# Two transformer layers with a routed mixture on one core: both borders of the mixture rebuilt, and the routing's arithmetic cut into six parts

## The diff under test

First border: the rounding of the ternary weights leaves stage a, which keeps only their scales. Rows 0 to 11 and then 12 to 14 are normalised inside stage a; the way through memory of the last batch, row 15, moves to the start of stage m, beside the turns and logits of the other groups. The router's constants and the first four weight pieces are loaded earlier. Logits go over the groups in the order 0, 1, 2, 3, the shared expert in the order 2, 3, 0, 1.

Routing: counting matmuls run after the third chunk's projections instead of the fourth's, and the arithmetic that stood behind chunks 1, 2 and 3 is now in six parts behind chunks 2 to 7.

Second border: the first context batch is loaded in stage m, and its keys and values are projected before the gathered rows are there; the first batch has a program of its own that uses two more PSUM banks. The wait for the last stored results moves to GpSimd. Six instead of four weight pieces are split during the expert tiles, into buffers that are free by then. The ternary weights are loaded, scaled, clamped and placed one piece at a time in steps 2 to 13 of stage c.

```diff
--- before.py
+++ after.py
...
                 if ready(b - 2):
                     load_factor(b - 2)
-                if ready(b - 1):
+                if ready(b - 1) and b < B:
                     store_out(b - 1)
                 if ready(b + 3):
...
                         wait(sp, s["pool_set"], 14)
                     rows = shared["rows_dram"][b * ZERO_TILES * P:(b + 1) * ZERO_TILES * P, :]
                     sp.dma_start(rows.rearrange("(t p) d -> p t d", p=P),
                                  zeros[:].unsqueeze(1).broadcast_to([P, ZERO_TILES, D])).then_inc(shared["zeroed"], 16)
-                if ready(b - 1):
+                if ready(b - 1) and b < B:
                     store_factor(b - 1)
-
-            for j in range(M_STAGES):
-                sp.dma_start(shared["stage"][:, W_COLS * j:W_COLS * (j + 1)], shared["mix_dram"][j]).then_inc(shared["mix_staged"][j], 16)
+                if b == 2:
+                    for n in ("router", "upper", "rank", "tile_rank"):
+                        sp.dma_start(mix[n], mix[n + "_dram"]).then_inc(shared["mix_in"], 16)
+                j = b - (B - M_STAGES)
+                if 0 <= j < M_STAGES:
...
+            def aggregate_out(first, end):
+                for n in range(first, end):
+                    last = nc.vector.bn_aggr(mix["mv"][:, n, :], shared["stats"][:, n, :])
+                last.then_inc(s["aggr_done"], 1)
+
+            def normalise_out(first, end):
+                wait(dve, s["root_done"], 2 if end <= EARLY_ROWS else 4)
+                for n in range(first, end):
+                    nc.vector.tensor_scalar(mix["xn"][:, n, :], xres[:, n, :], mix["mv"][:, n, 0:1], mix["rstd"][:, n:n + 1],
+                                            ALU.subtract, ALU.mult)
+
...
-            def round_bit_weights(i):
-                w = bit_f[:, i, :]
-                if i == 2:
-                    wait(dve, s["bit_chain"], 3)
-                    nc.vector.tensor_scalar(w, w, bit_scale[:, i:i + 1], ROUND, ALU.mult, ALU.add).then_inc(s["bit_scaled"], 1)
-                wait(dve, s["bit_scaled"], i + 1)
-                nc.vector.tensor_scalar(w, w, ROUND + 1, ROUND - 1, ALU.min, ALU.max).then_inc(s["bit_chain"], 1)
-                if i == 2:
-                    wait(dve, s["bit_chain"], 6)
-                    nc.vector.tensor_scalar(shared["bit_w"][i][:], w, ROUND, None, ALU.subtract)
 
...
                 if b == B - 1:
-                    for i in range(3):
-                        round_bit_weights(i)
+                    normalise_out(0, EARLY_ROWS)
+                if b == B:
+                    wait(dve, s["aggr_done"], 3)
+                    aggregate_out(EARLY_ROWS, B - 1)
+                    normalise_out(EARLY_ROWS, B - 1)
 
...
+            def root_out(first, end, step):
+                wait(pool, s["aggr_done"], 2 * step + 2)
+                settle()
+                nc.gpsimd.tensor_scalar(mix["rstd"][:, first:end], mix["mv"][:, first:end, 1], LN_EPS, 1.0,
+                                        ALU.add, ALU.mult).then_inc(s["root_done"], 1)
+                wait(pool, s["root_done"], 2 * step + 1)
+                settle()
+                nc.gpsimd.tensor_tensor(mix["rstd"][:, first:end], mix["rstd"][:, first:end], mix["half_neg"][:, first:end],
+                                        ALU.pow).then_inc(s["root_done"], 1)
+
...
+def early_weight(shared, part, j):
+
+    if j < 4:
+        return shared["early_" + part][:, 1024 * j:1024 * (j + 1)]
+    whole = shared["x_" + part + "1"] if j == 4 else shared["h_" + part]
+    return whole[:].rearrange("p k t -> p (k t)")
+
...
+    shared["y_stored"] = y_stored
+    ORDER = 0, 1, 2, 3, 0, 1
+    SHARED_ORDER = 2, 3, 0, 1
     TOTAL = SHARED_CHUNKS * GROUPS_OF_TILES
     chunk_of = lambda m: (m // SHARED_CHUNKS, m % SHARED_CHUNKS)
     ready = lambda i: 0 <= i < ROW_TILES
...
 
         @block.sync
         def _(sp):
-            for dst, src in ((router_sb[:], router), (upper_sb[:], upper), (rank_sb[:], rank), (tile_sb[:], tile_rank)):
-                sp.dma_start(dst, src).then_inc(s["in0"], 16)
+            uses = 16 * (B // 2)
+            sp.wait_ge(last_of["out_done_sem"], B)
+            sp.dma_start(last_of["out_dram"].rearrange("u p t -> p u t"), last_of["heads_out"][:]).then_inc(last_of["out_stored_sem"], 16)
+            sp.wait_ge(last_of["out_stored_sem"], uses)
+            src = last_of["out_dram"]
+            for name, rows in (("total", bass.AP(src.tensor, src.offset + HD0 * D, [[16 * D, HEADS0], [32, HD0], [1, 32]])),
+                               ("val", bass.AP(src.tensor, src.offset, [[16 * D, HEADS0], [D, HD0], [1, D]]))):
+                sp.dma_start(last_of[name][:], rows).then_inc(last_of[name + "_in_sem"], 16)
...
             logits(3)
             for m in range(TOTAL):
                 up(m)
-                if m == 3:
+                if m == 2:
                     count()
...
-            def normalise(i):
-                wait(dve, s["rstd_done"], 2)
-                for t in range(3):
-                    b = TILES * ORDER[i] + t
-                    nc.vector.tensor_scalar(xn[:, b, :], xres[:, b, :], mv[:, b, 0:1], rstd[:, b:b + 1],
-                                            ALU.subtract, ALU.mult).then_inc(s["xn_v"], 1)
...
+            def block_runs():
                 dve.wait_ge(s["lg_ready"], 5)
-                counted = misc[0][:, 0:2 * P].rearrange("p (k b e) -> p k b e", k=2, e=EXPERTS)
...
+            def expert_starts():
                 chain("blocks", nc.vector.tensor_scalar(ends[0][:, PAD:], runs[0][:, PAD + B - 1, :], 1.0 / P, 0.5 - 1.0 / 256,
...
+            def places():
+                place, row = runs[1][:, PAD:, :], runs[0][:, PAD:, :]
                 chain("bases", nc.vector.tensor_tensor(place, runs[0][:, PAD - 1:PAD - 1 + B, :],
...
             split_weights(0)
+            dve.wait_ge(last_of["total_in_sem"], 16 * (B // 2))
+            nc.vector.reciprocal(last_of["inv"][:], last_of["total"][:]).then_inc(s["last_chain"], 1)
+            dve.wait_ge(s["last_chain"], 1)
+            nc.vector.scalar_tensor_tensor(last_of["factor"][:], last_of["inv"][:], gates[:, 0:1], last_of["mask_out"][:, B - 1, :],
+                                           ALU.mult, ALU.mult).then_inc(s["last_chain"], 1)
             split_low(2)
+            split_weights(1)
+            dve.wait_ge(s["last_chain"], 4)
+            nc.vector.bn_stats(stats[:, B - 1, :], xres[:, B - 1, :]).then_inc(s["last_chain"], 1)
+            dve.wait_ge(s["last_chain"], 5)
+            nc.vector.bn_aggr(mv[:, B - 1, :], stats[:, B - 1, :]).then_inc(s["last_chain"], 1)
+            dve.wait_ge(s["last_chain"], 8)
+            nc.vector.tensor_scalar(xn[:, B - 1, :], xres[:, B - 1, :], mv[:, B - 1, 0:1], rstd[:, B - 1:B],
+                                    ALU.subtract, ALU.mult).then_inc(s["xn_v"], 1)
             split_low(3)
-            split_weights(1)
             choose()
             choose_two()
             for m in range(TOTAL):
...
+                if m == 2:
+                    block_runs()
+                if m == 3:
+                    expert_starts()
+                if m == 4:
+                    places()
+                if m == 5:
+                    owners()
+                if m == 6:
+                    picked_weights()
+                if m == 7:
                     shares()
-                if m == 2:
-                    places()
-                if m == 3:
-                    owners()
                 n, j = chunk_of(m)
...
             settle()
-            nc.gpsimd.tensor_tensor(rstd[:], rstd[:], half_neg[:], ALU.pow).then_inc(s["rstd_done"], 1)
-            pool.wait_ge(s["rstd_done"], 2)
+            nc.gpsimd.tensor_tensor(xres[:, B - 1, :], xres[:, B - 1, :], last_of["weighed"][:], ALU.add).then_inc(s["last_chain"], 1)
+            pool.wait_ge(s["last_chain"], 6)
             settle()
-            for i in range(4):
-                b = TILES * ORDER[i] + 3
-                nc.gpsimd.tensor_scalar(xn[:, b, :], xres[:, b, :], mv[:, b, 0:1], rstd[:, b:b + 1],
-                                        ALU.subtract, ALU.mult).then_inc(s["xn_p"], 1)
-            pool.wait_ge(s["xn_p"], 5)
-            pool.wait_ge(s["xn_v"], 12)
+            nc.gpsimd.tensor_scalar(rstd[:, one], mv[:, one, 1], LN_EPS, 1.0, ALU.add, ALU.mult).then_inc(s["last_chain"], 1)
+            pool.wait_ge(s["last_chain"], 7)
+            settle()
+            nc.gpsimd.tensor_tensor(rstd[:, one], rstd[:, one], half_neg[:, one], ALU.pow).then_inc(s["last_chain"], 1)
+            pool.wait_ge(s["xn_v"], 1)
             pool.wait_ge(s["route"], ROUTE["index"])
             pool.wait_ge(shared["zeroed"], 16 * ZERO_PIECES)
             settle()
...
+    def pj_of(a, c):
+
+        return sc[c - 4] if a.is_number(0) and c >= 4 else pj[c % 2]
...
+            def both(b):
+                step(b)
+                load_bits(b)
```

(142 more changed lines are left out.)

331 lines of the change are left out of this document (188 added, 143 removed).

## What the kernel has to compute

```python
def _moe_forward(...):
    shared = jnp.einsum('ti,hi->th', jax.nn.silu(x @ sh_gate_w.T) * (x @ sh_up_w.T), sh_down_w)
    logits = x @ router_weight.T
    probs = jax.nn.softmax(logits.astype(jnp.float32), axis=-1)
    top_v, top_i = jax.lax.top_k(probs, TOP_K)                 # 2 of 8 experts
    top_v = top_v / top_v.sum(axis=-1, keepdims=True)
    combine = (jax.nn.one_hot(top_i, E, dtype=top_v.dtype) * top_v[..., None]).sum(axis=1)
    for e in range(E):
        gu = x @ gate_up_proj[e].T
        gate, up = (gu[:, :I_MOE], gu[:, I_MOE:])
        cur = jax.nn.silu(gate) * up @ down_proj[e].T
        out = out + cur * combine[:, e:e + 1]
    return out + jax.nn.sigmoid(x @ shared_gate_w.T) * shared

# second attention: 16 query heads, 4 key and value heads, root-mean-square norms on q and k
q = rms_norm((hidden_states @ Wq).reshape(B, S, N_HEADS, HEAD_DIM), q_norm_w)
k = rms_norm((encoder_hidden_states @ Wk).reshape(B, S_enc, N_KV_HEADS, HEAD_DIM), k_norm_w)

# feed-forward: the weights are rounded to -1, 0, 1 by the mean of their absolute values
scale = 1.0 / jnp.clip(jnp.mean(jnp.abs(w)), EPS)
q = jnp.round(jnp.clip(w * scale, -1.0, 1.0)) / scale
```

## Where the time went without the edit

| what | value |
|---|---|
| median of three runs | 1101.52 us |
| the profiled execution's own time | 1102.94 us |
| its span, first to last instruction | 1101.1 us |
| TensorE busy (matmul) | 939.5 us, 85% |
| VectorE busy | 769.4 us, 70% |
| ScalarE busy | 554.2 us, 50% |
| GpSimd busy | 352.6 us, 32% |
| mean granted TensorE clock | 0.944 |

### Its profile

How to read it: one execution, slowest core, us unless ns; L and a number is a source line. 1 busy time by engine, 2 the same in 40 slices (tenths; PEclk the granted TensorE clock), 3 DMA queues, 4 the chain that set the end, 5 groups by cost and what they waited for, 6 DMA issues and landing times. The chain is left out here.

```text
span 1101.1 us, 20697 instructions
## 1 busy us (share of the span) xinstructions
PE 939.5 (85%) x6663; PEld 731.8 (66%) x6670; DVE 769.4 (70%) x1428; ACT 554.2 (50%) x1067; POOL 352.6 (32%) x487
## 2 busy tenths in 40 slices
PE   2799999986397988999458999999999999985775
PEld 1555555553386877999336888888888888873454
DVE  5788888862466433655347888888888888775886
ACT  1178887776133421566234544544444454443675
POOL 3002221111307500000333444444455444432771
PEclk9999999997578998999768999999999999997999
DMA  3344454421225420354220000000000000000001
GB/s 119 113 156 160 155 171 159 157 67 41 85 58 167 129 77 1 107 159 126 91 77 1 6 17 19 23 15 15 14 14 15 14 14 0 1 1 0 16 29 34
DMA packets 61484, 72.17 MB, mean 66 GB/s; under 512 B 10963, under 2 KB 51876, under 8 KB 61412
## 3 DMA queue, kind: packets, MB, share of 16 engines
q1 hardware_dynamic: 58340, 62.85, 17.9%
q0 software_dynamic: 3072, 8.39, 2.5%
HBM read 37.21 MB, written 21.10 MB: 53 GB/s over the span
## 5 line engine op out<-in xcount | busy, mean ns | idle before, releaser
L493 ACT ACTIVATE a_probs<-a_p 128x512 f32<-128x512 f32 x256 | 140.1, 595 | 56.2 <-PE a_p L301 54.1
L388 DVE TENSOR_REDUCE a_mx<-a_p 128x4 f32<-128x1024 f32 x128 | 153.1, 1218 | 14.7 <-PE a_p L279 14.6
L301 PE MATMUL a_p<-a_stack 32*128 32x256 f32 x512 | 92.7, 329 | 15.8 <-ACT a_probs L493 12.4
L301 PEld LDWEIGHTS a_p<-a_stack 32*128 32x128 f32 x512 | 60.6, 185 | 62.1 <-ACT a_probs L493 43.4
L1668 ACT ACTIVATE c_sq<-c_pj 128x512 f32<-128x512 f32 x80 | 47.8, 597 | 104.8 <-PE c_pj L1349 104.8
L1419 PE MATMUL c_out<-c_late_hi,c_o_hi 128*128 128x256 f32 x256 | 86.9, 340 | 1.7 <-DVE c_o_lo L1560 1.7
L1770 POOL TENSOR_TENSOR c_rms<-c_ms,c_half_neg 128x4 f32<-128x4 f32 x80 | 81.8, 1023 | 12.2 <-POOL c_ms L1767 0.4
L1796 POOL DMA_INDIRECT c_gathered<-results_dram,index x32 | 31.9, 998 | 163.7 <-DVE c_half_neg L1633 156.0
L1775 POOL TENSOR_TENSOR c_probs<-c_probs,c_inv 128x512 f32<-128x512 f32 x64 | 66.3, 1036 | 44.5 <-DVE c_inv L1555 44.5
L1767 POOL TENSOR_SCALAR c_ms<-c_ssq 128x4 f32<-128x4 f32 x80 | 16.3, 204 | 183.9 <-DVE c_ssq L1522 183.8
L279 PE MATMUL a_p<-a_stack 31*128 31x256 f32 x512 | 67.2, 346 | 6.9 <-DVE a_mx L388 4.1
(11 more groups left out here) (293 smaller groups left out, 2720.7 us busy)
## 6 DMA issues: line engine op xcount, KB each, us to landing
a_stack<-a_split SPq DMA_DIRECT2D x48, 256.0 KB
stage<-in_mix_w_dram SPq DMA_DIRECT2D x19, 384.0 KB, 3.3
stage<-in_att_w_dram SPq DMA_DIRECT2D x10, 512.0 KB, 3.6
rows_dram<-a_zeros SPq DMA_DIRECT2D x13, 384.0 KB, 4.0
m_xn<-rows_dram SPq DMA_DIRECT2D x39, 128.0 KB, 2.2
results_dram<-m_xn SPq DMA_DIRECT2D x39, 128.0 KB, 1.7
a_out_dram<-a_heads_out SPq DMA_DIRECT2D x16, 256.0 KB, 2.4
a_bit_f<-in_bit_w_dram SPq DMA_DIRECT2D x12, 256.0 KB, 3.6
```

The source lines that it names most:

```text
L301: last = nc.tensor.matmul(p2[k % 2][:, c * D:(c + 1) * D], stacks[n % SLOTS][rows, g, 1, c * P:(c + 1) * P], stacks[n % SLOTS][rows, g, 0, ...
L388: nc.vector.tensor_reduce(out, p1[pair][:].rearrange("p (i c s) -> p i c s", i=2, c=2), AX.X, ALU.max, negate=True).then_inc(s["max_done"], 1)
L493: nc.scalar.activation(probs[g % 2][:, j, :, :].rearrange("p c t -> p (c t)"), p2[k % 2][:], ACT.Exp).then_inc(s["exp_done"], 1)
```

## Expected

The prediction took the tensor engine's waits for chains on other engines and queues, in three stretches, to bound the end. Its terms, 17 + 6 + 21 - 3 = 41 us saved, gave 1060 us, range 1048 to 1072.

## Timing with the edit

The edit saved 3.3% of the run time.

The changed kernel takes 1064.67 us (median of four runs, 1064.16 to 1067.74) against 1101.99 us for the kernel before, measured four times: a ratio of 0.9667, with a 95% interval of 0.9639 to 0.9696, or 37.3 us less. The forecast was 1060 us with a range of 1048 to 1072. The profiled execution spans 1063.1 us; TensorE is busy for 935.2 us of it, nearly as long as before (939.5 us), so waiting was removed and not work, and its mean granted clock rose from 0.944 to 0.958.

A forecast was written before the change was run, and what follows sets the result against it.

The forecast's parts named there:

- First border: Between first attention and first shared chunk: last row's product at about 280.5, chunk at 293, about 17 us earlier.
- The rounding in front of the factor: At the first border: rounding leaves from ahead of the last batch's product, which moves from 281.06 to about 280.5.
- Routing: Shared chunks: six need about 24 us instead of 29.8, arithmetic fitting VectorE's idle time of about 2 us; 6 us saved.
- Second border: Before second batch's query projection: context, keys and values go ahead of the gather; projection at about 568, 21 us saved.
- Given back: Losses of 3 us: two more pieces split during the experts (1 us), three small operations in 12 attention steps (2 us).
- The way to the other side: Attention loop: rounding delays softmax or projections over 3.5 us in each of 12 steps, ending near 1104 us; slower 0.02.

## Review

### Why the prediction was right, and where a term was off

**The cause of the outcome.** The kernel became 37.3 us faster (1101.99 to 1064.67 us), mainly because at both borders of the mixture the work that does not depend on the last arriving row was taken out from behind it. From the attention's last product to the first shared chunk it was 44.3 us and is 24.9 us, which is 19.4 us; from the last expert result to the second batch's first query projection it was 60.0 us and is 44.5 us, which is 15.5 us. Both were tested by putting the order back alone. With no group turned before the last row, the first of these distances was 33.4 us, 8.5 us more, and the kernel took 1077.08 us. With keys and values of the first batch projected only after the gathered row, the second distance was 52.5 us, 8.0 us more, and the kernel took 1072.11 us. The third part is the routing: alone in the kernel before it gave 5.4 us (1097.52 against 1102.88 us). Of the first border's other 10.9 us the trace of the kernel without early turns shows 5.9 us between the last row's product and the first turn, where one row is normalised instead of all, and 4.4 us ahead of that product, where VectorE no longer rounds weights before it computes the row's factor. The second border's other 7.5 us were not taken apart.

**First border, forecast 17 us.** The step was: the last row's way through memory stays, its product runs at about 280.5 us, the last turn at 284.5, and the chunk 8.45 us later at 293. Measured were 281.56, 285.40 and 293.85, and the 8.45 us came out exactly. The mechanism was right, and the nearness of the number is partly luck. The net gain of 16.4 us is 19.4 us won in the border less 3.0 us lost ahead of it, in the first attention, of which the forecast had nothing; and the row's product came 2.5 us sooner after the attention's last product (12.7 instead of 15.1 us), where the forecast had 0.6 us. The two errors had opposite signs. The way through memory has a part that no run here changed: the last batch's sums are stored at 267.68 in the kernel before and their load is issued at 269.76 us, 2.1 us later, and the factor's load is issued 1.4 us after its store. The Trainium skill, page "DMA: Bandwidth & Descriptors", section "Anatomy of one DMA — SWDGE (gpsimd) path", gives a fixed part of about 2.0 us for each transfer on the GpSimd path, which is another than that of these transfers of SyncE; the 2.1 us of this trace are near it and the 1.4 us below it. The part between, from the load of the sums to the store of the factor, does depend on VectorE: it took 7.4 us before, 4.5 us in the changed kernel, and 2.8 us where VectorE computed the factor ahead of its other work.

**The rounding in front of the factor.** The forecast let its leaving bring the product 0.6 us forward. With the rounding left out of the kernel before, the last row's product came 10.5 us after the attention's last product instead of 15.1, and the first turn 4.7 us nearer to it, and yet the time did not change (1102.65 against 1102.88 us). That run does not price the rounding cleanly: GpSimd wrote ones in place of the rounded weights, and beside this writing VectorE took 5.27 us instead of 1.05 us for three normalisations, for which TensorE then waited 1.54 us at a granted clock of 0.50. What moving the rounding alone would have bought stays open.

**Routing, forecast 6 us.** The step was: six chunks at some 4.2 us each bring the sixth product about 24 us after the first chunk's start. It came after 24.3 us in the changed kernel and also when the routing alone was changed. The sum behind it does not give 24, however: six times 4.21 us are 25.3 us. The first product comes 6.7 us after the start, the next two 1.5 and 2.1 us after one another, then 5.5, 4.2 and 4.2 us; that this adds up to 24.3 is partly luck. The parts fit the idle time that VectorE had in each chunk, and nothing was taken back at the later group borders. From the sixth product to the last expert result the changed kernel needs 187.6 us against 189.1 us before, although two more weight pieces are split there. With the routing alone changed it was 187.3 us, so this gain too belongs to the routing, and the two pieces cost some 0.4 us, where the forecast had 1 us given back for them.

**Second border, forecast 21 us, measured 15.5 us.** This is the term that was mis-sized. The forecast put the second batch's query projection at about 568 us and knew that the last weight piece is still loaded before it, but named no wait for it. What it costs is order: ScalarE and VectorE served the first step's squares and maxima only behind a piece that needs the stage buffer free, then a transfer, then two copies. ScalarE waited 3.13 us for the transfer and VectorE 2.59 us for ScalarE, and TensorE stood idle for 7.37 us before the second batch's query projection. Without that piece the wait was 3.63 us, the border 3.8 us shorter, and the kernel took 1059.26 us, 5.4 us less than the changed kernel. So 3.8 of the missing 5.5 us are shown to be this piece; for the other 1.7 us no run shows a cause.

**Given back, forecast 3 us.** The rounding in the attention loop was priced at 2 us and costs none: a step takes 26.35 us with it (nine steps, 665.87 to 903.03 us), 26.39 us in the kernel before (676.90 to 914.39 us), and 26.35 us with the loop's rounding left out, a kernel that took 1065.17 us. TensorE is busy for 98.4 of 100 us there, and the three small operations fall into idle time of ScalarE (46 us in 100) and VectorE (16 us in 100). The 1.2 us that the second attention lost fell in its first steps, where TensorE came back from the 7.37 us of idle time at the lower clock: a 512-column matmul began every 0.43 us instead of every 0.23 us from 550.3 on. Without the last piece it came back from 3.63 us of idle time and began one every 0.43 us as well.

**The way to the other side** was rounding that delays each step by more than 3.5 us. It is refuted by the step's length. Its sum was also a little short: 12 times 3.5 us are 42 us, less than the 44 us that it was to eat.

### What to carry to other kernels

At a border between two stages, list what really depends on the last row to arrive, and let all else (turns, logits of other groups, keys and values) run in front of it; putting either order back made its border 8.5 and 8.0 us longer. But look at what the moved work stands in front of: the splits that VectorE now does first hold up the last row's factor by 1.8 us. Engines that work in order should not meet a transfer ahead of the next stage's first operations: a copy that waits for a load costs its wait to all that stands behind it, and without the one piece the border here was 3.8 us shorter. Fit small work into a loop whose bound is another engine: three operations in each of 12 steps were free. And when a step is left out to price it, look at what its replacement does to the other engines.

### What the runs showed of the hardware that was not expected

VectorE was slow beside a fill on GpSimd. In the kernel before with the rounding left out, GpSimd wrote three pieces of 128x2048 from 288.35 to 293.64 us, and three normalisations of 128x256 on VectorE that started at 289.16 took 5.27 us; in the kernel before they took 1.05 us. One execution shows it, and it was not looked into further.

TensorE's clock makes the same border differ from run to run, and makes single removals hard to read. Around the logits the kernel before was granted 0.71 from 292 to 300 us, and the two kernels made from it, one with the routing's new order and one without the rounding, had 0.50 in the same 8 us. Their way from the first turn to the first chunk took 21.4 and 23.1 us instead of 19.4 us, of which 1.5 us in the second are the wait for normalised rows. The Trainium skill, page "TensorE: Matmul & The Clock Gate", section "What's actually happening", says that the throttled clock is the default and that activity releases it. That agrees with this trace for the idle part: from 276 to 284 us TensorE did nothing and the clock was 0.50. In the busy part it was not always released: from 300 to 308 us TensorE was busy for 8.00 us with logits and turns, and the clock was 0.50.

The first attention lost 3.0 us though no instruction of its first batches was changed in kind; 2.6 us of it are there when GpSimd adds the first batch's row (87.07 instead of 84.44 us). The granted clock from 65 to 70 and from 70 to 75 us, in the kernel before and then in the kernel after:

```profile
65.00:70.00 5.00, 3.52 (x43) 2.28 (x44) 4.36 (x11) 3.21 (x7) 0.11 (x1) 1.00 0.50 173
70.00:75.00 5.00, 5.00 (x68) 2.74 (x62) 4.75 (x7) 4.11 (x10) 1.11 (x1) 1.00 0.50 180
```

```profile
65.00:70.00 5.00, 3.06 (x34) 2.03 (x35) 2.59 (x9) 2.98 (x6) 0.00 (x0) 0.86 0.43 145
70.00:75.00 5.00, 5.00 (x38) 2.33 (x36) 4.46 (x8) 2.22 (x6) 1.22 (x1) 0.50 0.24 83
```

(Columns: stretch, length, busy time and count of PE, PEld, DVE, ACT and POOL, granted clock, DMA share, GB/s.) The clock fell behind a wait for the row of maxima of 2.35 us, where it was 2.00 us before, and 38 matmuls ran in 5 us instead of 68. All five profiles of the changed kernel and its variants show a granted clock below 1.00 between 65 and 75 us; the kernel before and the two kernels made from it show 1.00. In the kernel after, the load of context rows issued at 61.5 us also landed later (6.7 us after its issue instead of 4.9 us), and VectorE waited 2.38 us for it instead of 0.60 us. What makes these transfers slower, the new places of the buffers or something else, was not tried and stays open.
